# Convolution with pre-normalisation: the first copy split, unit 1 normalised earlier, a mean moved, and three filter operations on GpSimd

### Which function is being tuned?

```python
def _gn(v, G=32, eps=1e-05):                 # 32 groups of one channel each
    g = v.reshape(B_, G, C_ // G, H_, W_)
    m = jnp.mean(g, axis=(2, 3, 4), keepdims=True)
    s = jnp.var(g, axis=(2, 3, 4), keepdims=True)
    return ((g - m) / jnp.sqrt(s + eps)).reshape(v.shape)

def _L0_conv_ref(x, weight, P, bias):        # kern: 9 weighted points per filter, spread bilinearly over 7x7
    kern = construct_kernel(weight, P)
    out = jax.lax.conv_general_dilated(x, kern, window_strides=(1, 1), padding=[(3, 3), (3, 3)],
                                       dimension_numbers=('NCHW', 'OIHW', 'NCHW'), feature_group_count=1)
    return out + bias[None, :, None, None]

# x: (32, 32, 56, 56) float32
x = x + _L0_conv_ref(_gn(x), L0_conv_weight, L0_conv_P, L0_conv_bias)
```

### Which lines change?

Five things are done. GpSimd's first `shift` (unit 0, streams 0 to 2) is cut in two: stream 0 alone, with a semaphore of its own, then streams 1 and 2. GpSimd also takes one filter sum (`sums4[:, 2:4]`) and the low parts of filters 1 and 2 from VectorE, and its `normalise(1)` then comes before the `shift` of unit 0's streams 3 to 5, not after it. ScalarE normalises unit 1 before its last `high` of unit 0, and casts filter 0 one step sooner. VectorE does `filter_low(0)` before `differences(0, 0)` and `mean(2, 0)` after `filter_low(4)`. TensorE's matmuls on zeros around `variance(1)` become 26 and 6 where they were 12 and 8.

```diff
             high(0, 0, *BATCHES[0], first=True)
+            filter_high(0)
             high(0, 0, *BATCHES[1], first=True)
             squares(1, 1)
-            filter_high(0)
             filter_high(1)
...
             filter_high(3)
+            normalise(1, 1, first=True)
             high(0, 0, *BATCHES[5], first=True)
-            normalise(1, 1, first=True)
...
             low(0, 0, *BATCHES[0])
-            filter_sum(1, sums4[:, 2:4], kern[:, 0:2], kern[:, 2:4])
             low(0, 0, *BATCHES[1])
+            filter_low(0)
             differences(0, 0)
-            filter_low(0)
             spread(1)
             second_differences(0, 0)
             newton_step(1, 1)
-            filter_low(1)
             low(0, 0, *BATCHES[2])
             low(0, 0, *BATCHES[3])
             second_differences(0, 2)
             low(0, 0, *BATCHES[4])
-            filter_low(2)
             filter_low(3)
...
             low(1, 1, *BATCHES[0])
-            mean(2, 0)
             low(1, 1, *BATCHES[1])
             filter_low(4)
+            mean(2, 0)
...
+            def shift_streams(u, par, s, count, done):
+
+                pool.wait_ge(hi_ready, NS * u + s + count)
+                pool.wait_ge(lo_ready, NS * u + s + count)
...
-                                   src[32 * f:32 * f + 32, line * past:run]).then_inc(shifted[par][b], DMA)
+                                   src[32 * f:32 * f + 32, line * past:run]).then_inc(done, DMA)
...
             normalise(0)
-            for u in range(UNITS):
+            pool.wait_ge(kern_ready, 2)
+            pool.wait_ge(last_group_normalised, NORMS)
+            pool.tensor_tensor(flat(sums4[:, 2:4]), flat(kern[:, 0:2]), flat(kern[:, 2:4]), ALU.add
+                               ).then_inc(outer_sums_ready, 1)
+            shift_streams(0, 0, 0, 1, first_stream_shifted)
+            shift_streams(0, 0, 1, 2, shifted[0][0])
+            for n in (1, 2):
+                pool.wait_ge(whi_ready, n + 1)
+                src, dst = filters(n)
+                pool.tensor_tensor(flat(w[:, 1, dst]), flat(src), flat(w[:, 0, dst]), ALU.subtract
+                                   ).then_inc(middle_wlo_ready, 1)
+            pool.wait_ge(middle_wlo_ready, 2)
+            normalise(1)
+            shift(0, 0, 1)
+            shift(0, 0, 2)
+            for u in range(1, UNITS):
                 shift(u, u % 2, 0)
                 shift(u, u % 2, 1)
...
-            warm(12)
+            warm(26)
             variance(1)
-            warm(8)
+            warm(6)
...
-                        if c == 0 and p == 0 and s % 3 == 0:
+                        if c == 0 and p == 0 and first and s == 0:
+                            pe.wait_ge(first_stream_shifted, SHIFTS)
+                        elif c == 0 and p == 0 and (s == 1 if first and s < 3 else s % 3 == 0):
                             pe.wait_ge(shifted[par][s // 3], SHIFTS * (nth + 1))
```

More of the change, by code:

```diff
@@ L159, in build @@
         ends_zeroed = sem("ends_zeroed")
+        first_stream_shifted = sem("first_stream_shifted")
         hats = sem("hats")
@@ L171, in build @@
         filt_summed = sem("filt_summed")
+        outer_sums_ready = sem("outer_sums_ready")
+        middle_wlo_ready = sem("middle_wlo_ready")
         whi_ready = sem("whi_ready")
@@ L424, in filter_high @@
             def filter_high(n):
-                act.wait_ge(filt_summed, (2, 1, 3, 0, 0)[n])
+                act.wait_ge(filt_summed, (2, 1, 0, 0, 0)[n])
+                act.wait_ge(outer_sums_ready, (0, 0, 1, 0, 0)[n])
                 act.wait_ge(kern_ready, 2)
@@ L768, in _ @@
                 pool.memset(xb[:, :, 3 * b + 2, 1, SLOTS - 1], 0.0).then_inc(ends_zeroed, 1)
+            pool.memset(xb[:, 0, 0, 1, SLOTS - 1], 0.0).then_inc(ends_zeroed, 1)
             def shift(u, par, b):
-                pool.wait_ge(hi_ready, NS * u + 3 * b + 3)
-                pool.wait_ge(lo_ready, NS * u + 3 * b + 3)
+                shift_streams(u, par, 3 * b, 3, shifted[par][b])
+            def shift_streams(u, par, s, count, done):
+                pool.wait_ge(hi_ready, NS * u + s + count)
+                pool.wait_ge(lo_ready, NS * u + s + count)
                 line = QS * PER
-                run = 3 * 2 * SLOTS * line
-                src = xs[:, par, 3 * b:3 * b + 3].rearrange("p s a n q m -> p (s a n q m)")
-                dst = xb[:, par, 3 * b:3 * b + 3].rearrange("p s a n q m -> p (s a n q m)")
+                run = count * 2 * SLOTS * line
+                src = xs[:, par, s:s + count].rearrange("p s a n q m -> p (s a n q m)")
+                dst = xb[:, par, s:s + count].rearrange("p s a n q m -> p (s a n q m)")
                 for g in (0, 2, 1, 3):
@@ L797, in normalise @@
                                        ).then_inc(last_group_normalised, 1)
-            pool.wait_ge(ends_zeroed, THIRDS)
+            pool.wait_ge(ends_zeroed, THIRDS + 1)
             pool.wait_ge(xn_zeroed, 6)
             normalise(0)
-            for u in range(UNITS):
+            pool.wait_ge(kern_ready, 2)
[14 more added lines that the diff above has]
+            for u in range(1, UNITS):
                 shift(u, u % 2, 0)
@@ L877, in warm, with convolve @@
                     pe.matmul(ps_s[:, 0:N], zeros[:, 0:128], zeros[:, 0:N], start=True, stop=True)
-            warm(12)
+            warm(26)
             variance(1)
-            warm(8)
-            def convolve(u, par, s, nth, first_row=0, end=ROWS, into=None):
+            warm(6)
+            def convolve(u, par, s, nth, first_row=0, end=ROWS, into=None, first=False):
                 i, j = STREAMS[s]
@@ L891, in convolve @@
                     if n == 2 and order[c - 1][0] == 1:
-                        pe.wait_ge(wlo_ready, FILTER_OF[s])
+                        if FILTER_OF[s] in (2, 3):
+                            pe.wait_ge(middle_wlo_ready, FILTER_OF[s] - 1)
+                        else:
+                            pe.wait_ge(wlo_ready, {1: 1, 4: 2, 5: 3}[FILTER_OF[s]])
                     wide = min(QW, width(s) - q)
                     for p, xs_or_xb in ((HALF, xs), (0, xb)):
-                        if c == 0 and p == 0 and s % 3 == 0:
+                        if c == 0 and p == 0 and first and s == 0:
+                            pe.wait_ge(first_stream_shifted, SHIFTS)
+                        elif c == 0 and p == 0 and (s == 1 if first and s < 3 else s % 3 == 0):
                             pe.wait_ge(shifted[par][s // 3], SHIFTS * (nth + 1))
@@ L928, in step @@
                     if not last or s < 6:
-                        convolve(u, par, s, nth)
+                        convolve(u, par, s, nth, first=first)
                 if last:
```

### What did one profiled run look like?

One profiled execution on the slowest core, in us unless ns is written; L12 is line 12 of the kernel. 1 busy time (PEld: TensorE's weight loads), 2 busy tenths in 40 slices (PEclk: granted clock), 3 DMA queues, 4 the chain that ended last, 5 costly groups with the idle time before them and its releaser, 6 DMA issues.

```text
span 308.8 us, 9928 instructions
## 1 busy us (share of the span) xinstructions
PE 291.3 (94%) x3527; PEld 198.9 (64%) x3527; DVE 259.9 (84%) x426; ACT 208.0 (67%) x328; POOL 142.8 (46%) x256
## 2 busy tenths in 40 slices
PE   6955997999999999999999999999999999999991
PEld 3733675666666666666666666666666666666681
DVE  4599688989899898989898989989898989897241
ACT  3687676869687695959686968769595968470300
POOL 6134628273645455372828364545546282825000
PEclk9897999999999999999999999999999999999997
DMA  8968735699999999999999999999999986769605
GB/s 143 152 128 201 174 91 139 155 217 210 232 207 229 242 207 229 213 233 221 211 216 226 221 216 214 210 223 236 224 209 232 204 196 164 174 164 232 150 2 107
DMA packets 128383, 59.10 MB, mean 191 GB/s; under 512 B 122196, under 2 KB 122196, under 8 KB 128356
## 3 DMA queue, kind: packets, MB, share of 16 engines
q1 hardware_dynamic: 115268, 24.90, 45.1%
q0 software_dynamic: 9312, 33.04, 41.2%
q10 hardware_dynamic: 3776, 0.80, 1.4%
HBM read 12.88 MB, written 12.85 MB: 83 GB/s over the span
## 4 chain that ended last, share of the span: by engine, by line
PE 89%; DVE 3%; DMA 2%; POOL 2%; issue 2%; ACT 0%; DVEq 0%; POOLq 0%; ACTq 0%
PE ps_eo L898 29%; PE ps_x L898 21%; PE ps_s L898 21%; PE ps_y L898 14%; DMA xb<-xs 1%; DMA wnat<-L_conv_weight 1%; PE ps_eo L862 1%; POOL xb L782 1%; DVE xs L532 1%; PE ps_x L862 1%; DVE e L489 1%; PE ps_stat L828 1%; POOL xn L794 1%; PE ps_x L845 1%; DVE sums L681 0%
## 5 line engine op out<-in xcount | busy, mean ns | idle before, releaser
L782 POOL DMA_DIRECT2D xb<-xs x192 | 93.7, 494 | 132.1 <-DVE xs L532 126.2
L898 PE MATMUL ps_eo<-xs,w 128*64 128x392 f16 (+2 forms) x576 | 98.2, 323 | 0.1
L898 PE MATMUL ps_eo<-xb,w 128*64 128x392 f16 (+2 forms) x576 | 98.0, 323 | 0.0
L898 PEld LDWEIGHTS ps_eo<-xs,w 128*64 128x64 f16 x576 | 61.6, 109 | 26.7 <-DVE part L536 0.4
L898 PE MATMUL ps_s<-xb,w 128*64 128x392 f16 (+2 forms) x396 | 70.6, 328 | 3.2 <-DMA xb<-xs 3.2
L898 PE MATMUL ps_s<-xs,w 128*64 128x392 f16 (+2 forms) x396 | 70.7, 328 | 1.8 <-ACT m L378 1.8
L898 PE MATMUL ps_x<-xb,w 128*64 128x392 f16 (+1 forms) x402 | 69.2, 324 | 0.0
L898 PE MATMUL ps_x<-xs,w 128*64 128x392 f16 (+1 forms) x402 | 69.1, 324 | 0.0
L898 PEld LDWEIGHTS ps_eo<-xb,w 128*64 128x64 f16 x576 | 61.5, 109 | 1.8
L898 PEld LDWEIGHTS ps_s<-xs,w 128*64 128x64 f16 x396 | 43.2, 110 | 21.3 <-ACT m L378 2.2
L372 ACT ACTIVATE xs<-e 128x900 f16<-128x900 f32 x48 | 45.9, 956 | 13.2 <-DVE e L489 11.5
(11 more groups left out here) (100 smaller groups left out, 416.2 us busy)
## 6 DMA issues: line engine op xcount, KB each, us to landing
xb<-xs POOLq DMA_DIRECT2D x96, 168.8 KB, 3.8
xb<-xs POOLq DMA_DIRECT2D x96, 166.9 KB, 3.7
xraw<-x SPq DMA_DIRECT2D x124, 98.0 KB, 4.5
out<-result SPq DMA_DIRECT2D x120, 98.0 KB, 3.9
xraw<-x ACTq DMA_DIRECT2D x4, 98.0 KB, 4.1
out<-result SPq DMA_DIRECT2D x4, 56.0 KB, 2.3
out<-result ACTq DMA_DIRECT2D x4, 56.0 KB, 2.4
out<-result SPq DMA_DIRECT2D x4, 42.0 KB, 2.5
```

The costliest lines, as they stand in the source:

```text
L782: pool.dma_start(dst[32 * g:32 * g + 32, 0:run - line * past], src[32 * f:32 * f + 32, line * past:run]).then_inc(shifted[par][b], DMA)
L898: last = pe.matmul(into[p:p + HALF, :, 0:PER * wide], w[:, n // 2, s, q, t, :], moving.rearrange("p n q m -> p n (q m)"), start=fresh and ...
```

### How fast was the old version?

| | before |
|---|---|
| time, median of 3 runs | 309.94 us (307.97 to 313.49) |
| the profiled execution's own time | 310.6 us |
| its span | 308.8 us |
| mean granted TensorE clock | 0.982 |
| PE busy | 291.3 us (94%) |
| DVE busy | 259.9 us (84%) |
| ACT busy | 208.0 us (67%) |
| POOL busy | 142.8 us (46%) |

### What happened to the run time?

Slower: a run takes 2.3% more time than it did.

| | before | after |
|---|---|---|
| time, median | 310.25 us (307.97 to 313.49, 4 runs) | 316.62 us (316.32 to 316.82, 4 runs) |
| the profiled execution's own time, its span | 310.6 us, 308.8 us | 316.54 us, 314.7 us |
| mean granted TensorE clock, profiled execution | 0.982 | 0.981 |
| PE / DVE / ACT / POOL busy | 291.3 / 259.9 / 208.0 / 142.8 us | 293.9 / 262.1 / 208.1 / 150.9 us |

The ratio is 1.023, with a 95% interval of 1.0173 to 1.0286: the change costs 5.4 to 8.9 us. Some executions run several microseconds longer, most of them at a lower granted clock, and all ratios here leave those out (of the four before, the one of 313.49 us).

The account below looks back on a forecast made before the run. TensorE bounds the kernel, so only its first 55 us count. Stream 3's late copy adds 1 us and the lower clock 1.4, less possible savings: +1.3 us, giving 311.2 us, range 307.6 to 314.0.

Parts of the forecast that it names:

- TensorE's timeline of the first 55 us decides: Whole kernel: matmuls follow one another once the third unit runs, so only TensorE's first 55 us can move the time.
- The gain at streams 0 to 2: Unit 0's start: stream 0 runs from 25 to 27 us at full clock; TensorE ends streams 1 and 2 near 31.6, not 35.1.
- stream 3's late copy takes this back: Unit 0, stream 3: its copy lands near 36 us, 5.3 us after first issue, against a stream start at 35.1 before.
- When the copy goes out: GpSimd: the copy, behind two filter operations and unit 1's normalisation, is issued from 31.0 us instead of 28.4.
- The second filter subtraction on GpSimd: GpSimd, ahead of unit 1's normalisation: this filter operation is over near 27.7 us.
- The normalisation: GpSimd, unit 1, ahead of the copy of stream 3: it takes 3.27 us.
- VectorE was said to shed three operations: VectorE sheds three operations of about 0.7 us each, which TensorE was not waiting for here.
- The clock: In front of stream 3: TensorE idles over 4 us, so the clock falls there instead, costing 1.4 us more.
- TensorE's next wait moves along and absorbs nothing: After the variance at 43.3 us, about 2 us late: the next wait, ended at 54 us, moves along, absorbing nothing.
- unit 1 is normalised some 2 us sooner: Unit 1's normalisation comes some 2 us sooner, though TensorE was not waiting for it here.
- The way to the other side: Strongest opposite case: short GpSimd operations, stream 3's copy landed by 34.5 us, clock kept; about 308.6 us. No chance of its own given.

### Why was the prediction wrong?

It forecast 311.2 us (307.6 to 314.0), nearly the same as before; the time is 316.62 us, with a ratio of 1.023 to before. It named the mechanism, the late copy of stream 3, and forecast 1.3 us of loss where 6.4 us came.

**The main cause of the outcome.** In the changed kernel GpSimd issues the copy of unit 0's streams 3 to 5 at 34.58 us, 6.2 us later than before (28.37 us), because two filter subtractions and the normalisation of unit 1 stand in front of it, and they and VectorE's operations beside them stretch each other. TensorE has done streams 0 to 2 by about 31 us, idles till 39.3 us and then runs stream 3 at the 1.2 GHz level, in 4.13 us in place of 2.15. Its last matmul comes 6.3 us later. Counted from VectorE's second evacuation of the filters, a point ahead of all that the change moves, the loss in the traces is 7.3 us (the last matmul comes 6.3 us later, and the changed kernel's execution had come to that point 1.0 us sooner). With the copy put ahead of the normalisation again, 3.7 us of it went; with the three filter operations put back on VectorE instead, 3.1 us (by estimate 3.6 us, but for a slow prologue in the execution traced); with both, 6.3 us. With nothing changed on GpSimd but TensorE kept busy with 34 matmuls on zeros in that wait, stream 3 took 2.12 us and the kernel 314.2 to 315.4 us: the low clock at stream 3 costs 2 us.

**That TensorE's timeline of the first 55 us decides: right.** From the variance matmul in the first unit to the last matmul it is 258.8 us in every one of the eight kernels traced.

**The gain at streams 0 to 2: right, and somewhat better.** The prediction had stream 0 run from 25 to 27 us at full clock and stream 2 end near 31.6 us. TensorE met stream 0's copy at 23.9 us and stream 1's at 26.6 us, after a wait of 0.6 us, and ended stream 2 near 31 us, at a granted clock of 1.00.

**That stream 3's late copy takes this back: right in kind.** The prediction had 5.3 us from first issue to landing; it was 4.7 us (34.58 to 39.26).

**When the copy goes out: wrong, and this step failed.** The prediction said 31.0 us; it was 34.58 us. It put together the durations of rows in which GpSimd and VectorE were hardly in each other's way. Two terms were too small, and a third was put at nothing:

- The second filter subtraction on GpSimd was to be over at 27.7 us and was over at 29.91 us. It waits for ScalarE's cast, which stands behind a copy of a difference that VectorE computes. GpSimd's first subtraction (1.17 us) ran at the same time, and that difference took 2.69 us where it took 1.09 us before. The second subtraction took 1.62 us and stretched the next difference to 2.06 us.
- The normalisation was taken at 3.27 us, as before. It took 4.62 us, because it now stands where VectorE is busy with operations that read two tensors in SBUF. The same normalisation of unit 0 took 2.11 to 2.14 us in all eight traces, with ScalarE busy but at most 0.4 us of such VectorE work beside it; with nothing but this order put into the kernel before, unit 1's took 5.67 us, as VectorE had such work all through it.
- VectorE was said to shed three operations, and what GpSimd costs it stood in no term. The three pieces of VectorE's work that moved to GpSimd, 0.69 us each on VectorE, took 1.67, 1.17 and 1.62 us there and cost VectorE 0.95, 1.60 and 0.97 us in stretched operations (1.38 for 0.43 us, 2.69 for 1.09, 2.06 for 1.09). VectorE shed 2.07 us and lost 3.52 us.

The Trainium skill, "GPSIMD Engine Reference", section 1 (Specifications), says that GpSimd's SBUF interfaces are shared with VectorE and are contended for by VectorE instructions with two SBUF inputs; the stretched operations here are of that kind, the difference of 1.09 us that took 2.69 us above all, so the trace agrees. The Trainium skill, "SBUF — State Buffer", section "SBUF: two separate sides", calls the shared pair "an **exclusive lock**, not a bandwidth split" that the first to start keeps for its instruction. That the difference ends 0.97 us after GpSimd's subtraction, about its own length, fits a lock, but no run shows the lock itself. By the recorded starts, moreover, the difference was first (23.95 against 24.50 us), and it was the one that waited. With only the order changed in the kernel before, it is the other way about: the normalisation is recorded from 24.84 us, and two VectorE operations recorded from 25.25 and 25.78 us still ran in their usual 0.62 and 1.09 us, while the first of its two instructions took over 2.8 us in place of 1.1. So the recorded starts do not tell who gets the pair.

**The clock: right that it falls in front of stream 3, low in size.** The prediction took 1.4 us; stream 3 took 4.13 us against 2.12 us when TensorE was kept busy, 2.0 us.

**That TensorE's next wait moves along and absorbs nothing: right.** ScalarE's `m`, the evacuation that this wait is for, starts at 59.9 us in place of 53.6 us; it moved by the full 6.3 us.

**That unit 1 is normalised some 2 us sooner: wrong.** GpSimd's part ended at 34.64 us, 1.0 us later than before (33.61 us), and ScalarE's began 0.6 us sooner.

**The way to the other side did not come.** A copy landed by 34.5 us with the clock kept was put at 308.6 us. Stream 3 started at 35.12 us before, so this would have saved 0.6 us, and the sum gives 309.3 us.

**Parts that did nothing.** With only the first copy split in the kernel before, the ratio was 1.0029 (0.9998 to 1.0059): TensorE only reaches stream 3 sooner, waits for a copy that is no earlier, and takes the slow clock at streams 3 and 4 instead of at stream 0. ScalarE's earlier normalisation does no harm that the runs show. With it kept and both GpSimd changes undone, ScalarE's `m` ahead of stream 3 starts 1.4 us sooner than before, by the same count, and TensorE does not wait for it. The 2.0 us that TensorE waits for `m` in the changed kernel come with the filter operations on GpSimd: there ScalarE waits 2.07 us for the stretched difference. The wait for the copy covers them. VectorE waits 4.84 us in front of the moved mean, up to 45.7 us, off the chain. With both GpSimd changes undone, 1.0 us of loss is left in the trace: stream 3 starts 0.7 us sooner but runs in 3.86 us in place of 2.15, at the low clock, as it also does with the split alone. ScalarE's order, the moved mean, the earlier low part of filter 0 and the matmuls on zeros were not run alone. The ratio with both undone (1.0108, 1.0021 to 1.0194) also holds two executions of about 314 us that were not traced, so a further loss stays open.

### What carries over to other kernels?

A row's duration holds only in the company in which it ran: before work is moved to GpSimd, look at what VectorE does at the new place, and if it is tensor-with-tensor work in SBUF, count on both being longer and on whatever waits for either. A first input delivered sooner was worth nothing by itself here; find the next delivery that the consumer meets, here stream 3's copy, and what stands in front of it on its queue. And where a wait of TensorE grows, take the stream behind it at the lower clock as the rows show it, and add the difference to the sum.

### What did the runs show of the hardware that was not expected?

- GpSimd's normalisation of 32 partitions, twice 784 elements, took 2.11 us at best, 3.27 us for unit 1 before, 4.62 us after, and 5.67 us in both kernels in which it stood ahead of the copy with VectorE's filter work still on VectorE. VectorE was busy beside it for 1.2 of the 3.27 us, 3.5 of the 4.62 us and all of the 5.67 us.
- GpSimd's subtraction of 128x512 elements (1.17 to 1.62 us) holds up a VectorE difference that is recorded as started 0.55 us earlier, by 1.60 us, more than its own length.
- GpSimd's DMA issues did not suffer the same way: four in a row took 1.93 to 2.00 us in the first 60 us of every kernel, beside VectorE's subtractions too.
- Moving TensorE's idle time moves the slow clock with it: 3.56 us for stream 0 before, 4.13 us for stream 3 after, 5.7 us for streams 3 and 4 with the split alone.
